# High and low halves of queries and keys written once and doubled by GpSimd, in the self and cross attention of a decoder layer

**Profile.** The page is one execution under the profiler, slowest core; times in us unless marked ns, Lnnn a source line. Parts: engine busy times, 40 slices in busy tenths (PEclk is TensorE's granted clock), DMA queues, the critical chain, the costliest instruction groups (busy, mean ns, idle before and its releaser), DMA issues.

```text
span 1379.3 us, 51122 instructions
## 1 busy us (share of the span) xinstructions
PE 1226.4 (89%) x19272; PEld 819.7 (59%) x19272; DVE 1183.0 (86%) x2999; ACT 980.8 (71%) x1912; POOL 805.0 (58%) x1255
## 2 busy tenths in 40 slices
PE   5888898877899899999999999995999969999998
PEld 3666666655677777777777777774455543333333
DVE  5899999986899999998888888883687869999998
ACT  4788888874788888888888888884454436565564
POOL 6888888861266666654444344445233327676666
PEclk9999999997999999999999999998999979999999
DMA  8100000000000000000000000000000000000000
GB/s 180 59 3 2 3 3 3 3 2 2 3 4 3 2 3 3 3 6 14 17 16 15 17 14 17 14 7 2 1 1 0 0 1 14 18 18 18 18 17 24
DMA packets 26108, 18.92 MB, mean 14 GB/s; under 512 B 3905, under 2 KB 23345, under 8 KB 25905
## 3 DMA queue, kind: packets, MB, share of 16 engines
q1 hardware_dynamic: 25024, 15.83, 4.4%
q10 hardware_dynamic: 880, 0.17, 0.1%
HBM read 11.80 MB, written 4.19 MB: 12 GB/s over the span
## 4 chain that ended last, share of the span: by engine, by line
PE 36%; DVE 22%; issue 21%; POOL 12%; ACT 6%; POOLq 1%; DVEq 1%; DMA 0%; ACTq 0%
DVE V L1270 8%; PE B L232 5%; PE SS L982 4%; PE B L1004 4%; DVE negm L745 3%; PE PB L580 2%; PE PB L261 2%; PE PB L298 2%; PE B L561 2%; ACT QKT L733 2%; POOL r L888 2%; POOL rstdc L843 2%; DVE O L1249 2%; PE PB L301 2%; PE B L287 2%
## 5 line engine op out<-in xcount | busy, mean ns | idle before, releaser
L745 DVE TENSOR_REDUCE negm<-SS 128x8 bf16<-128x1024 f32 (+1 forms) x256 | 302.2, 1180 | 36.1 <-PE SS L518 34.2
L880 POOL TENSOR_TENSOR r<-r,mvc 128x256 f32<-128x256 f32 x64 | 39.3, 614 | 207.1 <-DVE mvc L830 207.1
L526 PE MATMUL SS<-mT,sel 32*128 32x128 bf16 (+1 forms) x2048 | 150.4, 223 | 0.9 <-ACT T L662 0.9
L530 PE MATMUL SS<-QKT 32*128 32x128 f16 (+1 forms) x2048 | 143.1, 215 | 0.0
L1236 POOL TENSOR_TENSOR P<-P 128x512 f32<-128x512 f32 x64 | 81.1, 1267 | 67.8 <-ACT P L1221 67.8
L518 PE MATMUL SS<-QKT 32*128 32x128 f16 (+1 forms) x2048 | 100.7, 215 | 17.9 <-DVE negm L745 8.8
L530 PEld LDWEIGHTS SS<-QKT 32*128 32x128 f16 (+1 forms) x2048 | 109.6, 111 | 0.0
L526 PEld LDWEIGHTS SS<-mT,sel 32*128 32x128 bf16 (+1 forms) x2048 | 106.0, 110 | 1.9 <-ACT T L662 1.6
L518 PEld LDWEIGHTS SS<-QKT 32*128 32x128 f16 x2048 | 72.2, 92 | 45.2 <-DVE negm L745 30.8
L1221 ACT ACTIVATE P<-B,gate 128x128 f32<-128x128 f32 x256 | 70.4, 413 | 34.9 <-PE B L1195 34.9
L369 DVE SCALAR_TENSOR_TENSOR P<-P,causal 128x1024 f32<-128x1024 f32 x64 | 86.1, 1366 | 0.0
(11 more groups left out here) (218 smaller groups left out, 3902.5 us busy)
## 6 DMA issues: line engine op xcount, KB each, us to landing
out_dram<-O SPq DMA_DIRECT2D x64, 64.0 KB, 1.5
cx<-in_ctx SPq DMA_DIRECT2D x32, 120.0 KB, 2.2
mask_rows<-in_mask_Bx1xS2x_bk SPq DMA_DIRECT2D x1, 960.0 KB, 13.9
X<-in_x SPq DMA_DIRECT2D x2, 256.0 KB, 3.2
w_f<-in_L_xattn_ffW SPq DMA_DIRECT2D x2, 256.0 KB, 3.2
gb<-in_L_xattn_g SPq DMA_DIRECT2D x3, 64.0 KB, 4.3
gb<-in_L_xattn_b SPq DMA_DIRECT2D x3, 64.0 KB, 5.7
id<-in_c_ident SPq DMA_DIRECT2D x1, 64.0 KB, 2.0
```

What stands on the lines that cost most here:

```text
L526: pe.matmul(SS[0:nkt, 2 + j % 2, h, :], sel[r, NG * bt + h, 0:nkt], mT[r, :], start=True, stop=False)
L530: mm = pe.matmul(SS[0:nkt, 2 + j % 2, h, :], QKT[r, p, bt, 1, h, 0:nkt], QKT[r, p, bt, 0, h, :], start=False, stop=True)
L745: v.tensor_reduce(negm[:, 2 * u:2 * u + 2, NG * b:NG * b + NG], SS[:, 0:2, :, 0:nk], AX, ALU.max, negate=True).then_inc(pa["max"].sem, 1)
```

**Old kernel.**

- median time of three runs: 1388.69 us (1387.67 to 1390.15)
- time of the profiled execution: 1381.39 us
- its span: 1379.3 us
- TensorE busy: 1226.4 us, 89%
- VectorE busy: 1183.0 us, 86%
- ScalarE busy: 980.8 us, 71%
- GpSimd busy: 805.0 us, 58%
- granted clock, mean: 0.977 of full speed

**Task.**

```python
def mha(q_in, k_in, qW, wW, oW, mask=None):
    q = (q_in @ qW).reshape(b, l, HEAD_DIM, N_HEADS)      # 16 heads of 8
    k = (k_in @ wW).reshape(b, m, HEAD_DIM, N_HEADS)
    s = jnp.einsum('bldn,bmdn->blmn', q, k)
    if mask is not None:
        s = jnp.where(mask, -1000000000.0, s)
    s = s / math.sqrt(HEAD_DIM)
    w = jax.nn.softmax(s, axis=2)
    x = jnp.einsum('blmn,bmdn->bldn', w, k)
    return x.reshape(b, l, HEAD_DIM * N_HEADS) @ oW
sa = mha(x, x, q1W, w1W, o1W, mask=None)
x = layer_norm(x + sa, g1, b1)
ca = mha(x, enc_output, q2W, w2W, o2W, mask=mask)
x = layer_norm(x + ca, g2, b2)
```

**Modification.** ScalarE writes each high half once, in the first block of its kind; VectorE writes each low half once. GpSimd then waits for `lo` and doubles both with two copies, and signals `dup`; the transposes of TensorE wait for `dup` in place of `lo`. In GpSimd's order the copies stand behind the `norm` stage and ahead of the copy to `nmr` and of the `outp` stage.

```diff
--- before.py
+++ after.py
@@ -182,7 +182,7 @@
               "OTt", "rden", "O", "wo", "took"]
         mla = {n: Signal(sem(f"mla_{n}")) for n in mn}
         an = ["stats", "aggr", "veps", "rstd", "cent", "xn", "base", "xnT_ps", "xnT", "proj", "hi", "v", "lo",
-              "qkA_ps", "qkA", "qkB_ps", "qkB", "S", "max", "mT_ps", "mT", "ST", "exp", "PV", "OT", "OTt",
+              "dup", "qkA_ps", "qkA", "qkB_ps", "qkB", "S", "max", "mT_ps", "mT", "ST", "exp", "PV", "OT", "OTt",
               "rden", "O", "O_ps", "OTT", "wo", "took", "statsc", "aggrc", "vepsc", "rstdc", "centc", "nrm", "gain", "done"]
         pa = {n: Signal(sem(f"pair_{n}")) for n in an}
 
@@ -621,7 +621,7 @@
                     rows()
                 if proj is not None:
                     s = proj
-                    pe.wait_ge(pa["lo"].sem, pa["lo"].at(s + 1))
+                    pe.wait_ge(pa["dup"].sem, pa["dup"].at(s + 1))
                     pe.wait_ge(pa["qkA"].sem, pa["qkA"].at(s))
                     if tran is not None:
                         pe.wait_ge(pa["OTT"].sem, pa["OTT"].at(tran + 1))
@@ -684,12 +684,11 @@
                     s = proj
                     act.wait_ge(pa["proj"].sem, pa["proj"].at(s + 1))
                     act.wait_ge(pa["qkB_ps"].sem, pa["qkB_ps"].at(s))
-                    act.activation(QK[:, 0, :, :, 0:2 * DH].rearrange("t b h (r d) -> t (b h) r d", r=2),
-                                   B0[:, 0:256].rearrange("t (n o d) -> t n o d", o=1, d=DH).broadcast_to(
-                                       [128, 2 * H, 2, DH]), ACT.Copy)
-                    act.activation(QK[:, 1].rearrange("t b h (r z d) -> t (b h) r z d", r=2, z=2)[:, :, :, 0, :],
-                                   B0[:, 256:512].rearrange("t (n o d) -> t n o d", o=1, d=DH).broadcast_to(
-                                       [128, 2 * H, 2, DH]), ACT.Copy).then_inc(pa["hi"].sem, 1)
+                    act.activation(QK[:, 0, :, :, 0:DH].rearrange("t b h d -> t (b h) d"),
+                                   B0[:, 0:256].rearrange("t (n d) -> t n d", d=DH), ACT.Copy)
+                    act.activation(QK[:, 1, :, :, 0:DH].rearrange("t b h d -> t (b h) d"),
+                                   B0[:, 256:512].rearrange("t (n d) -> t n d", d=DH), ACT.Copy
+                                   ).then_inc(pa["hi"].sem, 1)
                     act.wait_ge(pa["PV"].sem, pa["PV"].at(2 * s - 6))
                     act.activation(V[:, (p4 + 2) % 4].rearrange("t n (i r) -> t n i r", i=3)[:, :, 0:3:2, 0:DH],
                                    B0[:, 256:512].rearrange("t (n i d) -> t n i d", i=2, d=DH),
@@ -790,20 +789,18 @@
                 if proj is not None:
                     s = proj
                     v.wait_ge(pa["v"].sem, pa["v"].at(s + 1))
-                    v.tensor_tensor(QK[:, 0, :, :, 2 * DH:32].rearrange("t b h (r d) -> t (b h) r d", r=2),
-                                    B0[:, 0:256].rearrange("t (n o d) -> t n o d", o=1, d=DH).broadcast_to(
-                                        [128, 2 * H, 2, DH]),
-                                    QK[:, 0, :, :, 0:2 * DH].rearrange("t b h (r d) -> t (b h) r d", r=2), ALU.subtract)
+                    v.tensor_tensor(QK[:, 0, :, :, 2 * DH:3 * DH].rearrange("t b h d -> t (b h) d"),
+                                    B0[:, 0:256].rearrange("t (n d) -> t n d", d=DH),
+                                    QK[:, 0, :, :, 0:DH].rearrange("t b h d -> t (b h) d"), ALU.subtract)
             if part != 0:
                 if score is not None:
                     top(2)
             if proj is not None and part != (1 if score is None else 0):
                 s = proj
-                kv = QK[:, 1].rearrange("t b h (r z d) -> t (b h) r z d", r=2, z=2)
-                v.tensor_tensor(kv[:, :, :, 1, :],
-                                B0[:, 256:512].rearrange("t (n o d) -> t n o d", o=1, d=DH).broadcast_to(
-                                    [128, 2 * H, 2, DH]),
-                                kv[:, :, :, 0, :], ALU.subtract).then_inc(pa["lo"].sem, 1)
+                v.tensor_tensor(QK[:, 1, :, :, DH:2 * DH].rearrange("t b h d -> t (b h) d"),
+                                B0[:, 256:512].rearrange("t (n d) -> t n d", d=DH),
+                                QK[:, 1, :, :, 0:DH].rearrange("t b h d -> t (b h) d"), ALU.subtract
+                                ).then_inc(pa["lo"].sem, 1)
             if part != 0:
                 if outp is not None:
                     s = outp
@@ -865,6 +862,15 @@
                     po.wait_ge(pa["xnT_ps"].sem, pa["xnT_ps"].at(s))
                     apart(po)
                     po.tensor_copy(xn[:], Y[:, bass.ds(2 * (s - NP), 2), :]).then_inc(pa["xn"].sem, 1)
+                if proj is not None:
+
+                    s = proj
+                    q = QK[:, 0].rearrange("t b h (i j d) -> t (b h) i j d", i=2, j=2)
+                    k = QK[:, 1].rearrange("t b h (i r) -> t (b h) i r", i=2)
+                    po.wait_ge(pa["lo"].sem, pa["lo"].at(s + 1))
+                    apart(po)
+                    po.tensor_copy(q[:, :, :, 1, :], q[:, :, :, 0, :])
+                    po.tensor_copy(k[:, :, 1, :], k[:, :, 0, :]).then_inc(pa["dup"].sem, 1)
                 if proj is not None and cross(2):
                     s = proj
                     po.wait_ge(pa["S"].sem, pa["S"].at(4 * s - 4))
@@ -1455,7 +1461,10 @@
 
             po.wait_ge(mla["xo_ps"].sem, mla["xo_ps"].at(NP))
             po.wait_ge(mla["k2_ps"].sem, mla["k2_ps"].at(NP))
-            pair_steps(po, pool_pair, -3, 0)
+            pair_steps(po, pool_pair, -3, -2)
+            pair_steps(po, pool_pair, -2, -1, None, ("proj",))
+            pair_steps(po, pool_pair, -2, -1, None, ("norm",))
+            pair_steps(po, pool_pair, -1, 0)
             po.wait_ge(mla["took"].sem, mla["took"].at(NP))
             po.wait_ge(s_m, 16)
             pair_steps(po, pool_pair, 0, 4)
```

**Predicted.** No engine is full; a recurrent chain through all of them sets the step. 1389 us plus 57 us in self attention and 17 us in cross attention gives 1463 us, with 1430 to 1492 us for 8 times in 10.

**After the run.** Run time went up by 3.9%.

| | before | after |
|---|---|---|
| median time | 1389.25 us (1387.67 to 1390.15, 4 runs) | 1443.74 us (1436.72 to 1447.34, 4 runs) |
| profiled execution, its span | 1381.39 us, 1379.3 us | 1440.37 us, 1438.3 us |
| granted clock, mean | 0.977 | 0.968 |

The change makes the kernel slower: the ratio is 1.0387, with a 95% interval of 1.034 to 1.0435. The median rises by 54.5 us.

The account below looks back on a forecast made before the run.

Parts of the forecast that it names:

- Self attention: Copies stand behind the copy to Y; query transposes start at 527.65 instead of 525.75 us: 1.9 us a step, 57 us.
- one of 512 takes about 0.8 us: GpSimd's two added copies: scaled by elements from 598 ns for a copy of 384; both take 1.6 us.
- the allowances: Self attention: copy to Y ends 525.85 us, both copies near 527.5 us, query transposes can start about 527.65 us.
- Cross attention: Copies follow the low keys; VectorE's copy of transposed queries starts near 734.7 instead of 734.09 us: 0.6 us a step.
- The saving of the narrow writes: VectorE's low-key write falls from 0.68 to about 0.43 us, worth 0.25 us in cross attention only; ScalarE's are off the chain.
- The strongest way to the other side: Copies at twice the rate, hidden in self attention; only cross attention's 0.25 us remains: 1381 us; faster by over 0.2%: 0.04.
- A lower clock beside the longer waits: Risk that TensorE's longer waits lower the granted clock, taking the time beyond the forecast; no size given.

**Why the forecast of 1463 us had the right wait and came out 19 us too high.**

**The main cause of the measured outcome** is that two copies of GpSimd were put in series between VectorE's low halves and TensorE's transposes, on the chain of waits from one step to the next that sets the length of a step in both stages. In the changed kernel TensorE stands idle 60.1 us ahead of the transposes, all of it ended by the second copy, and the median rises by 54.5 us. With the copies alone and the wide writes of before the kernel took 1448.87 us beside 1386.4 us for the kernel before, a ratio of 1.0452; with the narrow writes alone, the doubled blocks left at zero, it took 1382.42 us, 0.997; with the hand-over through GpSimd, but 8 numbers copied in place of 1,024, 1395.73 us, 1.0055. The measured effects are not a sum of independent parts, yet their order is plain: the copies cost about 53 us beyond the hand-over, the hand-over 9 us, and the narrow writes alone give back 4 us. Of the copies' cost, their place behind GpSimd's copy of the rows to `Y` is a part: with the two copies moved ahead of it the kernel took 1420.48 us, 1.0236.

**Self attention, forecast as 1.9 us a step over 30 steps, 57 us: mis-sized.** A step became 1.25 us longer, 40 us over 32 steps. The place was right: the copies start when the copy to `Y` ends, and with the two copies moved ahead of it the step fell by 0.59 us, to 9.88 us. The size was wrong, and the step that failed is the time of one copy, "one of 512 takes about 0.8 us". It was worked out by elements from the mean of a GpSimd copy of 384 numbers in another stage, 598 ns. The line behind that mean (ns minimum, median and maximum, of the kernel before) shows what it mixes; the second line is the next copy of the same shape in that stage:

```profile
L453 POOL COPY Y<-Y x32: 498/505/1505, 18.2 to 301.3; 128x384 f16<-128x384 f16 x32
L456 POOL COPY Y<-Y x32: 504/1507/1513, 18.6 to 302.8; 128x384 f16<-128x384 f16 x32
```

Most of the copies of L453 take 505 ns and a few 1505 ns. In the changed kernel the second copy of 512 starts 0.55 us after the first, and both end 1.16 us after the first started, where the forecast had 1.6 us. The mean is about half of this error: by elements, the median of 505 ns gives 0.67 us a copy and 1.35 us for both. The rest is that one such copy took 0.61 us and the next began before its end. The remaining 0.2 us of the error is in the allowances: the first copy starts 0.06 us before the one to `Y` has ended, and TensorE 0.06 us after the last copy, where the forecast had put 0.2 us for the two.

The spread has to do with VectorE. In that stage VectorE clips the weights with an instruction whose two tensor operands both lie in SBUF. One such clip ran from 107.72 to 109.27 us: the copy of L456 that started inside it, at 108.13 us, took 1.50 us, and the copy of L453 that had started just ahead of it, at 107.68 us, took 0.50 us. In self and cross attention VectorE's instructions have at most one operand in SBUF, and all 128 copies of `QK` lie between 609 and 615 ns. The Trainium skill, "SBUF — State Buffer", section "Who interferes with whom", says that a VectorE instruction contends with a GpSimd one that reads SBUF when both of its inputs are in SBUF, and not with at most one there outside the two-port modes. The trace agrees: 1.50 us for a copy that starts beside the former, 0.61 us for one of another shape beside the latter. No run here changed VectorE's work to test it.

**Cross attention, forecast as 0.6 us a step over 32 steps, 17 us after a little was taken off: right in kind, and close because two errors went opposite ways.** A step became 0.43 us longer, 14 us. From the end of the low keys to the transposes it is 1.37 us, where it was 0.45 us and the forecast had 1.8 us, since the copies are shorter here too: 0.43 us too much. From the start of the transposes to VectorE's copy to `QKT` the forecast had 0.5 us, and it is 0.76 us (804.85 to 805.61 us), since the eight transposes take 0.62 us by their row and the copy starts 0.14 us later: 0.26 us too little. With the time of the copies right and all else as forecast, it would have been 0.17 us a step and not 0.43 us.

**The saving of the narrow writes, forecast as 0.25 us a step in cross attention only, because VectorE's write of the low keys is on the chain there: right once the copies are in, and not for the kernel before.** With the copies in the kernel, going from wide to narrow writes took the step in cross attention from 10.36 to 10.09 us and left self attention at 10.48 and 10.47 us. Without the copies it was the other way: 9.65 us in cross attention, where the saved time turns into a wait of 0.23 us for the next scores, and 9.04 in place of 9.22 us in self attention, where the maxima, and behind them ScalarE's copy of the keys, come sooner. What a shorter instruction is worth depended on what else stood on the chain.

**The strongest way to the other side, copies at twice the rate and hidden in self attention, did not come.** Each copy was about a quarter shorter than forecast, and they were not hidden: TensorE commonly waited 1.27 us for them in a step of self attention and 0.69 us in one of cross attention.

**A lower clock beside the longer waits was named as a risk and came, small.** In the middle of self attention three of 21 steps take 11.7 us in place of 10.6 us. In the second of them the windows of the kernel after (engine busy times, then the granted clock, the share of DMA, GB/s) are:

```profile
504.00:515.00 11.00, 8.63 (x195) 6.68 (x195) 8.86 (x19) 8.05 (x14) 7.56 (x15) 1.00 0.01 3
515.00:518.00 3.00, 1.73 (x22) 1.60 (x21) 1.41 (x4) 0.87 (x3) 1.35 (x3) 0.86 0.00 0
518.00:520.00 2.00, 2.00 (x28) 1.47 (x27) 1.24 (x4) 1.36 (x3) 1.68 (x4) 0.50 0.00 0
520.00:522.00 2.00, 2.00 (x32) 1.62 (x31) 1.23 (x4) 1.47 (x4) 1.68 (x3) 0.86 0.00 0
522.00:533.00 11.00, 8.73 (x201) 6.69 (x195) 8.76 (x20) 7.88 (x15) 6.73 (x13) 1.00 0.01 3
```

TensorE waits 1.27 us for the copies, until 516.41 us, and is busy for 1.73 us of the 3 us from 515 us on. The granted clock falls within them, to 0.86 on average, stands at 0.50, the level of 1.2 GHz, for the next 2 us, and is back at 1.00 from 522 us on. Such a step is 1.1 us longer, and the three come to about 3 us of the profiled execution. Its span is 59 us longer, not 54.5 us; 4 to 5 us of that had gone by before the first low halves were written, in its first 60 us with a granted clock of 0.89 in place of 1.00, a part that the change does not touch.

**What to carry to other kernels.**

Moving work from two busy engines to an idle one pays only if the idle one is not put in series: here 43 us less busy time on VectorE and ScalarE went with a gain of 4 us when it came alone, and 1.16 us of copies on an engine that was 58% busy gave 54 us of loss, because every step of the pipeline waits for them. Before such a move, ask of the new instruction who waits for its result, and what stands ahead of it in its own queue; order in the queue alone was worth some 20 us here. Take the duration of an instruction by analogy from rows beside the same neighbours, not from a mean of another stage, and look at its minimum, median and maximum first. And check a forecast that came close piece by piece: in cross attention a copy time that was too long hid a transpose time that was too short.

**What the runs showed of the hardware.**

- A GpSimd copy of 128x512 f16 in blocks of 8 or 16 numbers took 613 ns by its row, but the next instruction started 0.55 us after it. The Trainium skill, "Perfetto Trace Analysis", section "GPSIMD Engine Instruction", advises to time GpSimd by the distance from start to start, not by the reported duration; that two copies took 1.16 us and not 1.23 us bears it out. A copy of 8 numbers took 0.19 us.
- The copy to `Y`, which waits for a signal of the instruction ahead of it on GpSimd and reads what that one wrote, started 0.20 us after its end; a copy of other data behind it started 0.05 us before the end of the one ahead. Put in an order in which the wait had passed already, the copy to `Y` lost the 0.20 us.
- The stretches at half the clock came in the middle of self attention in the two kernels whose transposes wait 1.27 or 1.28 us in a common step for GpSimd (longest wait 1.6 us), and not in the one with the copies moved ahead, where the longest wait was 0.9 us, nor in the ones without copies. Why they come in some steps and not in others with the same wait stays open.
